# Ranking the experts over all pairs, a reordered schedule, regrouped last sums and fewer waits in a three-layer attention and expert kernel

## The chip, the cores and the metric

One core of a Trainium2 chip runs the kernel. The metric is the device time of one execution in microseconds. The engines are named as in the profile: PE is TensorE's matmuls, PEld its weight loads, DVE is VectorE, ACT is ScalarE, POOL is GpSimd, and SP is SyncE, which only starts DMAs here. A letter q behind a name (SPq) is that engine's sequencer.

## The reference

Four images of 64 channels and 16x16 points (256 tokens each) go through three layers, each with a residual; softmax, layer norm and gelu are the usual ones:

```python
q, k, v = Wq@x+bq, Wk@x+bk, Wv@x+bv                # layer 0, on channels, per image
x = gamma * (v @ softmax(q.T @ k).T) + x
t = tokens(x)                                      # (4, 256, 64)
t = t + attention(ln(t), heads=4, head_dim=16)     # layer 1
y = ln(t)                                          # layer 2: 8 experts, hidden 128
logits = y @ gate_w + gate_b
probs = softmax(logits)
vals, idx = top_k(probs, 2)                        # ties: the lower index first
out = t + sum_e w_e * (gelu(y @ W1[e] + b1[e]) @ W2[e] + b2[e])   # w_e = prob if chosen, else 0
```

## The kernel before, in words

The program is written by engine. Each engine goes through a list of named steps in the table `ORDER`, strictly in turn; a step is a name and a number, as `scores1:2`. A step waits on semaphores for its inputs and counts one up for its outputs. Nothing else orders the work, so a step that waits holds up all that stands behind it in its engine's list.

Layer 0 has the steps `qk`, `v1`, `logits`, `probs` and `values` on TensorE (per pair of images or per image). The logits' maxima are reduced on VectorE (`logits`, line 388), the exponentials are ScalarE's (`expo`), TensorE transposes them (`probs`, line 584), ScalarE copies the transposes out (`probs`, line 312), and `values` (line 593) multiplies them with v. VectorE divides and adds the residual, and takes mean and variance (`stat0`, `aggr0`). GpSimd makes rstd from the variance in two instructions (lines 263 and 265), VectorE normalises (`xn0`), TensorE transposes (line 602), and ScalarE copies that out.

Layer 1 projects (`proj`, lines 611 and 612; `projv`, line 620). Eleven steps `cross:0` to `cross:10` compute scores. `cross:n` does two things in one: up to n = 7 the scores of image n // 2, head pair n % 2 (line 652, into the PSUM tile `s_banks`), and from n = 3 on, three steps behind, the transposed scores, shifted by their maxima, of number n - 3 (line 654, into `st_banks`). VectorE reduces the scores to their maxima (`scores0`, `scores1`, line 438, 1024 elements a partition), TensorE transposes the maxima (`shift`, line 632), VectorE adds them to q (line 442). ScalarE takes the exponentials of `st_banks` (`softmax0`, `softmax1`, line 331), `mix` (line 669) multiplies with v, ScalarE copies (`ocopy`), `attend` transposes back and VectorE divides (line 448) and adds (`t2`). `stat1`, `aggr1`, `xn1` are the second norm.

Layer 2 works in two halves of two images. `glogits` (line 686) gives the gate's logits. VectorE adds the bias and subtracts the maximum (`gshift`, lines 463 to 467). ScalarE takes exponentials (`gshift`, line 339); as the neighbours are gelu, the table of functions is changed for it and back. `gpick` (lines 472 to 494) finds the two chosen experts with ten instructions on 32 elements, sums, divides and writes the weights into `cw` with four more, each value twice in adjacent groups of eight rows, once for a rounded high and once for a low part. TensorE transposes (`gweights`, line 694), ScalarE masks (line 343) and VectorE subtracts (line 498). `spread` (line 719) copies the weights over the channels, `cwb` (line 357) copies that out of PSUM. `up` (line 706) is one pair of experts' first matmul with gelu on ScalarE (`up`, line 349), `down` (line 744) the second for the pair, and `scale` (line 507; line 510 for a half's last pair, in two instructions) multiplies with the weights on VectorE. `ystart` (lines 729 to 732) puts the biases and the residual into a bank. At the end of a half GpSimd adds the scaled results of three pairs (`ysum`, lines 277 and 280), VectorE adds the two parts of that sum and the bank (`ybase`, lines 516 to 518) and the last pair (`yend`, lines 524 and 526), and SyncE stores.

`heat` is a matmul on zeros (line 752) that only keeps TensorE working. PSUM banks are handed on by `take`, which waits until the former user's reader is done:

```python
def take(bank, sem_, value):
    if bank in released:
        pe.wait_ge(*released[bank])
    released[bank] = (sem_, value)
```

Of the kernel before, what the change touches and what calls it, by code (L numbers as in the profile page):

```python
# [13 lines left out]
ALU = mybir.AluOpType  # L14
# [24 lines left out]
LAG = 3  # L39
LN_EPS = 1e-5  # L40
# [10 lines left out]
B_KEY = B_GB + TH * E  # L51
B_END = B_KEY + TH * E

# [7 lines left out]
        heat:0 qk:0 v1:0 logits:0 qk:1 v1:1 heat:0 probs:0 heat:0 heat:0 probs:1 heat:0 values:0 heat:0 heat:0  # L61
        heat:0 heat:0 values:1 logits:1 heat:0 xn0:0 heat:0 heat:0 projv:0 proj:0 heat:0 probs:2 xn0:1 heat:0
        cross:0 values:2 heat:0 cross:1 proj:1 probs:3 heat:0 shift:0 cross:2 xn0:2 heat:0 heat:0 heat:0
        values:3 cross:3 proj:2 projv:1 heat:0 heat:0 heat:0 shift:1 cross:4 xn0:3 heat:0 heat:0 proj:3 projv:2
        cross:5 mix:0 cross:6 attend:0 heat:0 shift:2 heat:0 mix:1 cross:7 heat:0 attend:1 projv:3 cross:8
# [4 lines left out]
        q1:0 expo:0 expo:1 probs:0 q1:1 probs:1 xn0:0 expo:2 expo:3 k2:0 q2:0 xn0:1 probs:2 q2:1 k2:1 probs:3  # L70
        xn0:2 softmax0:0 k2:2 q2:2 xn0:3 softmax1:0 q2:3 k2:3 softmax0:1 ocopy:0 softmax1:1 ocopy:1 softmax0:2
        softmax1:2 xn1:0 xn1:1 softmax0:3 ocopy:2 gshift:0 softmax1:3 up:0 ocopy:3 up:1 up:2 gweights:0 up:3
        up:4 cwb:0 up:5 xn1:2 cwb:1 up:6 up:7 xn1:3 cwb:2 cwb:3 up:8 gshift:1 up:9 up:10 gweights:1 up:11 up:12
        cwb:4 cwb:5 up:13 cwb:6 cwb:7 up:14 up:15""",
    "vector": """
        k1:0 v1:0 logits:0 logits:1 k1:1 v1:1 values:0 stat0:0 aggr0:0 values:1 xn0:0 stat0:1 logits:2 aggr0:1
        logits:3 v2:0 xn0:1 scores0:0 values:2 stat0:2 aggr0:2 scores1:0 xn0:2 shift:0 scores0:1 values:3
        stat0:3 scores1:1 v2:1 aggr0:3 shift:1 xn0:3 scores0:2 v2:2 scores1:2 scores0:3 attend:0 shift:2 t2:0
        stat1:0 aggr1:0 scores1:3 attend:1 t2:1 v2:3 stat1:1 xn1:0 aggr1:1 shift:3 xn1:1 gshift:0 gpick:0
        attend:2 t2:2 stat1:2 aggr1:2 attend:3 t2:3 gweights:0 stat1:3 xn1:2 aggr1:3 xn1:3 scale:0 gshift:1  # L80
        gpick:1 scale:1 scale:2 gweights:1 scale:3 ybase:0 scale:4 scale:5 yend:0 scale:6 scale:7 ybase:1 yend:1""",
    "gpsimd": """
        fill:0 gamma:0 selround:0 stat0:0 b2split:0 stat0:1 stat0:2 stat0:3 stat1:0 stat1:1 stat1:2 stat1:3
# [4 lines left out]
def step_order():  # L88

    return {engine: [(step.split(":")[0], int(step.split(":")[1])) for step in steps.split()] for engine, steps in ORDER.items()}  # L90


def program(nc, xp_d, xt_d, vecs, rowv_d, wqk_d, wv_d, ident_d, w_attn, w1_d, w2_d, sel_d, b2_d, out):
    with ExitStack() as ctx:
# [52 lines left out]
        key1, key2 = sb("key1", [P, 2, TH, E]), sb("key2", [P, 2, TH, E])  # L147
        pick1, pick2, pick = (sb(f"pick{i}", [P, 2, TH, E]) for i in range(3))
        second, picked = sb("second", [P, 2, TH, E]), sb("picked", [P, 2, TH, E])
        gmax, gsum, grec, kmax1, max2, kmax2 = (sb(f"g{i}", [P, 2, TH]) for i in range(6))  # L150
# [6 lines left out]
        ysum, base = sb("ysum", [P, 2, 2, 2, N]), sb("base", [P, 2, 4, N])  # L157
# [29 lines left out]
        ysum_ready, start_ready, start_read, res_ready, stored, dve_step = sems("ysum_ready", "start_ready", "start_read", "res_ready", "stored", "dve_step")  # L187
# [45 lines left out]
        def _(pool):  # L233

# [19 lines left out]
            def selround(_):  # L254
                pool.wait_ge(in_sel, 16)
                nc.gpsimd.tensor_copy(sel_r[:], sel[:]).then_inc(sel_rounded, 1)

            def stat(ln, b):

                if ln == 0 and b == 0:  # L260
                    pool.wait_ge(half_set, 1)
                pool.wait_ge(var_ready[ln], b + 1)
                nc.gpsimd.tensor_scalar(var_eps[:, ln, b, :], mv[:, ln, b, :, 1], LN_EPS, None, ALU.add).then_inc(eps_added[ln], 1)  # L263
                pool.wait_ge(eps_added[ln], b + 1)
                nc.gpsimd.tensor_tensor(rstd[:, ln, b, :], var_eps[:, ln, b, :], minus_half[:], ALU.pow).then_inc(rstd_ready[ln], 1)  # L265

            def b2split(_):

                pool.wait_ge(in_b2, 16)
                nc.gpsimd.tensor_copy(b2_hi[:], b2[:]).then_inc(b2_rounded, 1)  # L270
                pool.wait_ge(b2_rounded, 1)
                nc.gpsimd.tensor_tensor(b2_lo[:], b2[:], b2_hi[:], ALU.subtract).then_inc(b2_split, 1)

            def ysum_add(hf):

                pool.wait_ge(ye_ready, hf * (EP + 1) + 2)
                nc.gpsimd.tensor_tensor(ysum[:, hf, 0], ye[:, hf, 0], ye[:, hf, 1], ALU.add).then_inc(ysum_ready, 1)  # L277
# [567 lines left out]
```

## Time and profile before

| | us |
|---|---|
| median of 3 runs | 81.67 (81.41 to 82.01) |
| profiled execution | 82.07 |
| its span in the profile | 80.3 |
| mean granted clock of TensorE | 0.989 |

The times are those of the whole execution on the device; the span goes from the first to the last recorded instruction. Busy times in the profile, of the span: PE 69.7 us, PEld 41.3, DVE 48.5, ACT 41.1, POOL 17.5. Matmuls overlap one another, so that a step's length is read from the start of one to the start of the next.

### The profile page before, as it was taken

The page shows a single profiled execution, that of the slowest core. Times are in us where ns is not written, and L with a number is a line of the kernel's source. Part 1 is how long each engine was busy: PE and PEld are TensorE (multiplying, and loading weights), DVE is VectorE, ACT ScalarE, POOL GpSimd, SP SyncE. Part 2 cuts the span into 40 slices and gives each one's busy share as a digit, 9 for nine tenths or more (in the row PEclk, how much of TensorE's full clock was granted, in tenths as well). Part 3 has the DMA queues.
Part 4 walks back from the last instruction along what each step waited for, and adds up shares of the span by engine and source line. Part 5 has one row for each costly group of instructions (what it writes and reads, how often), then busy time and mean ns, then how long its engine had stood idle before and what let it go on. Part 6 is the DMA issues. An engine that isn't in the chain of part 4 may idle for free.

```text
span 80.3 us, 1476 instructions
## 1 busy us (share of the span) xinstructions
PE 69.7 (87%) x508; PEld 41.3 (51%) x513; DVE 48.5 (60%) x159; ACT 41.1 (51%) x74; POOL 17.5 (22%) x35
## 2 busy tenths in 40 slices
PE   4999999899799998996899999999989979999300
PEld 1477886555756764653557637344455335544100
DVE  1004906981986696542869525898418692699680
ACT  1420680097033162753533645998978999646000
POOL 7370301640040004000030400004400029006600
PEclk9999999999999999999999999999999999999995
DMA  0899300000000000000000000000000000000101
GB/s 21 221 255 311 130 0 0 0 0 0 8 0 0 4 0 0 0 0 8 0 0 0 0 8 0 4 0 0 0 0 0 0 8 0 0 0 0 65 0 65
DMA packets 2166, 2.23 MB, mean 28 GB/s; under 512 B 368, under 2 KB 1648, under 8 KB 2160
## 3 DMA queue, kind: packets, MB, share of 16 engines
q1 hardware_dynamic: 1872, 1.95, 8.1%
q10 hardware_dynamic: 288, 0.20, 0.8%
q8 instruction: 4, 0.07, 0.3%
q14 instruction: 2, 0.02, 0.1%
HBM read 1.88 MB, written 0.26 MB: 27 GB/s over the span
## 4 chain that ended last, share of the span: by engine, by line
PE 59%; DVE 19%; issue 8%; ACT 6%; POOL 2%; POOLq 2%; DVEq 0%
PE s_banks L652 8%; PE bank L752 6%; PE bank L744 5%; PE st_banks L654 5%; DVE nm_pad L438 5%; PE bank L669 4%; ACT p2t L331 4%; PE bank L593 4%; PE bank L757 3%; PE bank L602 3%; DVE xn L422 3%; PE s_banks L706 3%; DVE ye L507 3%; PE st_banks L584 2%; PE bank L706 2%
## 5 line engine op out<-in xcount | busy, mean ns | idle before, releaser
L438 DVE TENSOR_REDUCE nm_pad<-s_banks 128x4 f32<-128x1024 f32 x8 | 9.8, 1226 | 5.9 <-PE s_banks L652 5.9
L331 ACT ACTIVATE p2t<-st_banks 128x1024 f32<-128x1024 f32 x8 | 8.2, 1025 | 6.9 <-PE st_banks L654 6.9
L263 POOL TENSOR_SCALAR var_eps<-mv 128x2 f32<-128x2 f32 x8 | 1.8, 222 | 39.4 <-DVE mv L415 39.4
L652 PE MATMUL s_banks<-k,q 32*128 32x256 f32 x64 | 9.1, 399 | 1.4 <-DVE nm_pad L438 1.2
L706 PE MATMUL s_banks<-xs,w 64*128 64x512 f32 x22 | 9.4, 636 | 0.0
L654 PE MATMUL st_banks<-q2n,k 32*128 32x256 f32 x64 | 9.1, 399 | 0.1
L752 PE MATMUL bank<-warm 128*128 128x512 bf16 x26 | 8.7, 390 | 0.2 <-issue 0.2
L744 PE MATMUL bank<-hid,w 128*64 128x256 f32 x64 | 8.5, 391 | 0.0
L317 ACT COPY xs<-bank 128x256 f32<-128x256 f32 x8 | 3.0, 373 | 9.7 <-PE bank L602 9.7
L652 PEld LDWEIGHTS s_banks<-k,q 32*128 32x128 f32 x64 | 5.8, 184 | 3.3 <-issue 2.6
L349 ACT ACTIVATE hid<-s_banks,vec 128x512 f32<-128x512 f32 x11 | 7.4, 691 | 0.0
L422 DVE TENSOR_SCALAR xn<-t,mv,rstd 128x128 f32<-128x128 f32 x16 | 5.0, 356 | 2.3 <-POOL rstd L265 2.2
L744 PEld LDWEIGHTS bank<-hid,w 128*64 128x64 f32 x64 | 3.9, 136 | 4.9 <-issue 2.1
L654 PEld LDWEIGHTS st_banks<-q2n,k 32*128 32x128 f32 x64 | 5.7, 184 | 0.5 <-ACT p2t L331 0.5
L265 POOL TENSOR_TENSOR rstd<-var_eps,minus_half 128x2 f32<-128x2 f32 x8 | 5.7, 710 | 0.7
L357 ACT COPY cwb<-st_banks 128x512 f32<-128x512 f32 x8 | 4.4, 591 | 2.4 <-PE st_banks L719 2.4
L706 PE MATMUL bank<-xs,w 64*128 64x512 f32 x10 | 5.5, 629 | 0.0
L277 POOL TENSOR_TENSOR ysum<-ye 128x512 f32<-128x512 f32 x2 | 2.7, 1326 | 11.9 <-DVE ye L507 11.9
L507 DVE TENSOR_TENSOR ye<-bank,cwb 128x512 f32<-128x512 f32 x6 | 3.9, 683 | 1.6 <-PE bank L744 1.6
L306 ACT ACTIVATE p<-s_banks,nmax 128x256 f32<-128x256 f32 x8 | 3.1, 472 | 3.0 <-DVE nmax L388 3.0
L669 PE MATMUL bank<-p2t,v 128*32 128x256 f32 x64 | 4.3, 384 | 0.4 <-ACT p2t L331 0.4
L593 PEld LDWEIGHTS bank<-v,p1t 128*128 128x128 f32 x32 | 4.0, 191 | 1.2 <-issue 0.8
(105 smaller groups left out, 125.4 us busy)
## 6 DMA issues: line engine op xcount, KB each, us to landing
w<-in_w SPq DMA_DIRECT2D x2, 256.0 KB, 5.0
xp<-in_xp SPq DMA_DIRECT2D x2, 128.0 KB, 2.8
xt<-in_xt SPq DMA_DIRECT2D x1, 256.0 KB, 3.8
sel<-in_sel SPq DMA_DIRECT2D x1, 256.0 KB, 4.7
out<-res SPq DMA_DIRECT2D x2, 128.0 KB, 1.7
rowv<-in_rowv SPq DMA_DIRECT2D x1, 129.0 KB, 3.0
wqk<-in_wqk ACTq DMA_DIRECT2D x1, 128.0 KB, 2.8
wa<-in_w_attn SPq DMA_DIRECT2D x1, 100.0 KB, 4.5
```

Source lines behind the costliest of these rows:

```text
L331: nc.scalar.activation(p2t[:, hp, b % PRING], st_banks[:], ACT.Exp, scale=DH ** -0.5).then_inc(p2t_ready[hp], 1)
L349: nc.scalar.activation(hid[:, k % HRING, :], z_bank(k), ACT.Gelu, bias=col(V_B1 + k % E)).then_inc(hid_ready, 1)
L422: ins = nc.vector.tensor_scalar(xn[:, ln, b, t], (t1[:, b], t2_of(b))[ln][:, t, :].unsqueeze(1).to_broadcast([P, 2, C]), mv[:, ln, b, t, 0 ...
L438: nc.vector.tensor_reduce(nm, s_banks[:], AX_X, ALU.max, negate=True).then_inc(nmax2_ready[hp], 1)
L507: nc.vector.tensor_tensor(ye[:, hf, e], y_bank(i), gates, ALU.mult).then_inc(ye_ready, 1)
L593: last = nc.tensor.matmul(bank_misc[:, t * CV:(t + 1) * CV], p1t[:, b % PRING, j, rows(t)], v1[:, b // 2, j, b % 2, :], start=(j == 0), st ...
L652: last_s = nc.tensor.matmul(s_banks[:, h, t, :], q2[head(hp, h), b, rows(t)], k2[head(hp, h), b, :], start=True, stop=True, tile_position= ...
L654: last_st = nc.tensor.matmul(st_banks[:, h, t, :], k2[head(shp, h), sb_, rows(t)], q2n[head(shp, h), sb_, :], start=True, stop=True, tile_ ...
L669: last = nc.tensor.matmul(bank_o[hd * 32:(hd + 1) * 32, 0:N], v2[:, b, j, hd, :], p2t[:, hd // 2, b % PRING, hd % 2, j, :], start=(j == 0) ...
L706: nc.tensor.matmul(z_bank(k), w1[side(s), e * HID:(e + 1) * HID], xs[side(s), 1, 2 * hf:2 * hf + 2, :].rearrange("p b n -> p (b n)"), star ...
L744: last = nc.tensor.matmul(y_bank(i)[side(b), r, :], w2[:, 2 * e + r, :], hid[:, (2 * i + r) % HRING, b * N:(b + 1) * N], start=True, stop= ...
L752: nc.tensor.matmul(bank_o[:], warm[:, 0:P], warm[:], start=True, stop=True)
```

## The change

It has five parts.

The lists in `ORDER` are another order of the same steps, with one new step (`ythird:1`) and 34 `heat` where there were 31. Of the moves, on TensorE: `logits:1` ahead of `values:1`; `values:2` ahead of `cross:0`; `cross:5` ahead of `projv:2` and `proj:3`; `values:3` ahead of three heats; `ystart:0` behind `glogits:1`; `up:5` behind `gweights:1`; `down:3` ahead of `spread:2`; `ystart:1` and `up:6` as below.

```diff
-        heat:0 shift:3 heat:0 heat:0 xn1:0 cross:9 heat:0 xn1:1 mix:2 glogits:0 cross:10 up:0 mix:3 attend:2
-        up:1 attend:3 gweights:0 up:2 spread:0 ystart:0 xn1:2 up:3 xn1:3 down:0 spread:1 glogits:1 up:4 down:1
-        up:5 down:2 gweights:1 up:6 spread:2 down:3 down:4 down:5 spread:3 up:7 down:6 down:7 ystart:1""",
+        heat:0 qk:0 v1:0 logits:0 heat:0 qk:1 v1:1 probs:0 heat:0 heat:0 probs:1 heat:0 values:0 logits:1
+        values:1 heat:0 heat:0 heat:0 heat:0 heat:0 probs:2 xn0:0 heat:0 heat:0 projv:0 proj:0 values:2 cross:0
+        xn0:1 heat:0 heat:0 proj:1 cross:1 xn0:2 probs:3 heat:0 heat:0 heat:0 shift:0 cross:2 values:3 heat:0
+        cross:3 proj:2 projv:1 heat:0 heat:0 shift:1 cross:4 heat:0 heat:0 heat:0 heat:0 xn0:3 cross:5 projv:2
+        proj:3 mix:0 cross:6 heat:0 heat:0 shift:2 attend:0 mix:1 cross:7 heat:0 attend:1 projv:3 cross:8 heat:0
+        shift:3 heat:0 heat:0 heat:0 xn1:0 cross:9 heat:0 xn1:1 mix:2 glogits:0 cross:10 up:0 mix:3 attend:2
+        gweights:0 up:1 attend:3 spread:0 up:2 heat:0 xn1:2 up:3 spread:1 heat:0 xn1:3 down:0 glogits:1 ystart:0
+        up:4 down:1 down:2 gweights:1 up:5 down:3 spread:2 down:4 down:5 up:6 ystart:1 spread:3 up:7 down:6
+        down:7""",
```

On ScalarE `gshift:1` moves from behind `up:8` to ahead of it. On VectorE `aggr0:3` moves ahead of `scores1:1`, `values:2` with its statistics ahead of `scores0:0`, `ybase:1` ahead of `scale:6`; the list ends `yend:0 ybase:1 scale:6 ythird:1 scale:7 yend:1`. On GpSimd `b2split:0` moves ahead of `stat0:0`.

The ten instructions that pick the experts become three: all differences of pairs of a token's logits, their comparison with a small table that breaks ties, and the sum, which is each expert's rank. The rank is compared with 2 in the instruction that multiplies with the exponentials.

```diff
-                link(nc.vector.scalar_tensor_tensor(key1[:, hf], d[:, hf], 0.0, vec_te(B_KEY), ALU.is_ge, ALU.mult))
...
-                link(nc.vector.tensor_tensor(pick[:, hf], pick1[:, hf], pick2[:, hf], ALU.add))
+                link(nc.vector.tensor_tensor(ahead[:, hf], lg[:, hf].unsqueeze(2).to_broadcast([P, TH, E, E]),
+                                             lg[:, hf].unsqueeze(3).to_broadcast([P, TH, E, E]), ALU.subtract))
+                link(nc.vector.tensor_tensor(beaten[:, hf].rearrange("p t e f -> p t (e f)"), ahead[:, hf].rearrange("p t e f -> p t (e f)"),
+                                             rowv[:, B_TIE:B_END].unsqueeze(1).to_broadcast([P, TH, E * E]), ALU.is_ge))
+                link(nc.vector.tensor_reduce(rank[:, hf], beaten[:, hf], AX_X, ALU.add))
```

The gate's rows in `cw` are laid out anew, the two images beside each other and the low parts 32 rows further, so that two instructions write them where four did; the mask, `sel` and `b2` follow that layout. The table that rode in `rowv` grows by 32 columns (16 KB).

In the last half GpSimd adds only two pairs, then adds the two parts of its sum itself (`yfold`, also in the first half), and VectorE adds the third pair in a step of its own, `ythird`. `ybase` is two instructions instead of three.

```diff
+                if hf == 0:
...
+                    nc.gpsimd.tensor_tensor(ysum[:, hf, 1], ysum[:, hf, 0], ye[:, hf, 2], ALU.add).then_inc(ysum_ready, 1)
...
+                nc.gpsimd.tensor_tensor(yfold[:, hf], ysum[:, hf, 1 - hf, 0], ysum[:, hf, 1 - hf, 1], ALU.add).then_inc(yfolded, 1)
...
+            def ythird(hf):
...
+                link(nc.vector.tensor_tensor(base[:, hf, 2, :], base[:, hf, 1, :], ye[:, hf, 2, 0, :], ALU.add))
+                nc.vector.tensor_tensor(base[:, hf, 3, :], base[:, hf, 2, :], ye[:, hf, 2, 1, :], ALU.add).then_inc(third_added, 1)
```

Every engine keeps a list of what it has already waited for, and leaves out a wait for a semaphore's value that an earlier wait in its own list covers. In several steps the waits change places, so that the one for the likely last input comes last; `cross` now waits for `st_banks` and the shifted q first and for `s_banks` at the end.

```diff
+def unseen():
+    seen = {}
+    def fresh(sem_, value):
+        new = not SKIP_KNOWN or seen.get(sem_.name, 0) < value
+        seen[sem_.name] = max(value, seen.get(sem_.name, 0))
+        return new
+    return fresh
...
-                if bank in released:
+                if bank in released and fresh(*released[bank]):
                     pe.wait_ge(*released[bank])
```

## Rows read from the trace of the kernel before

**Rows 1.** Chain of waits of the whole span, shares by engine.

```profile
PE 59%; DVE 19%; issue 8%; ACT 6%; POOL 2%; POOLq 2%; DVEq 0%
```

**Rows 2.** Stretches of eight us: length, then busy (count) PE, PEld, DVE, ACT, POOL; clock; DMA.

```profile
64.00:72.00 8.00, 7.49 (x52) 3.68 (x50) 5.58 (x17) 6.25 (x11) 2.55 (x2) 1.00 0.01 2
72.00:80.30 8.30, 2.89 (x22) 1.40 (x20) 5.20 (x11) 1.52 (x3) 2.64 (x2) 0.89 0.09 32
```

**Rows 3.** Timeline, the end.

```profile
72.19 1.38 POOL L277 TENSOR_TENSOR ysum<-ye 128x512 f32<-128x512 f32 x1 [3.88 <-DVE ye L507]
...
72.48 1.38 DVE L526 TENSOR_TENSOR res<-base,ye 128x256 f32<-128x256 f32 x1
...
73.77 0.68 DVE L507 TENSOR_TENSOR ye<-bank,cwb 128x512 f32<-128x512 f32 x1
...
75.89 0.42 DVE L516 TENSOR_TENSOR base<-ysum 128x256 f32<-128x256 f32 x1 [0.78 <-POOL ysum L280]
...
77.73 0.43 DVE L526 TENSOR_TENSOR res<-base,ye 128x256 f32<-128x256 f32 x1
```

**Rows 4.** The chain in order of time: start, length, what.

```profile
15.51 0.14 issue
...
19.05 1.09 PE s_banks L652 x8
...
26.62 1.00 PE bank L593 x8
...
34.31 0.43 PE s_banks L652
...
36.72 0.46 issue
...
39.57 1.07 PE bank L669 x16
...
48.72 1.08 PE st_banks L654 x8
...
52.44 1.05 PE bank L706 x2
...
67.85 2.98 PE bank L744 x24
```

**Rows 5.** Timeline, 16 to 34: start, length, engine, line, instruction [idle before, releaser].

```profile
19.13 0.59 ACT L312 COPY p1t<-st_banks 128x512 f32<-128x512 f32 x1
...
25.66 1.23 DVE L438 TENSOR_REDUCE nm_pad<-s_banks 128x4 f32<-128x1024 f32 x1 [0.65 <-PE s_banks L652]
...
31.96 1.22 DVE L438 TENSOR_REDUCE nm_pad<-s_banks 128x4 f32<-128x1024 f32 x1
```

**Rows 6.** Timeline, 56 to 58.2, TensorE.

```profile
56.12 0.39 PE L729 MATMUL bank<-cwt,b_hi 128*128 128x256 f32 x1
...
56.68 0.38 PE L602 MATMUL bank<-ident,xn 128*128 128x128 f32 x2
...
56.99 1.13 PE L706 MATMUL s_banks<-xs,w 64*128 64x512 f32 x4
```

**Rows 7.** Timeline, second gate.

```profile
60.14 0.51 PE L686 MATMUL s_banks<-wa,xs 64*128 64x8 f32 x8
...
61.64 0.69 ACT L349 ACTIVATE hid<-bank,vec 128x512 f32<-128x512 f32 x1 [0.22 <-PE bank L706]
...
62.34 1.28 ACT L339 ACT_TABLE_LOAD   x1
...
63.64 0.23 ACT L339 ACTIVATE ex<-d 128x32 f32<-128x32 f32 x1
...
65.66 0.44 PE L694 MATMUL bank<-ident,cw 128*128 128x128 f32 x2 [0.51 <-DVE ye L507]
```

**Rows 8.** Groups by line: busy, mean ns of one, idle before.

```profile
L272 POOL TENSOR_TENSOR b_lo<-b,b_hi 128x128 fp32r<-128x128 f32 x1 | 0.5, 454 | 0.1
...
L474 DVE TENSOR_TENSOR pick<-key,g 128x32 f32<-128x32 f32 x2 | 0.4, 192 | 0.1
```

More of the change, by code:

```diff
@@ L60 @@
     "tensor": """
[L61 to L65, printed above, removed]
@@ L75 @@
-    "vector": """
[L76 to L81, printed above, removed]
+        heat:0 qk:0 v1:0 logits:0 heat:0 qk:1 v1:1 probs:0 heat:0 heat:0 probs:1 heat:0 values:0 logits:1
@@ new lines @@
+        gweights:0 up:1 attend:3 spread:0 up:2 heat:0 xn1:2 up:3 spread:1 heat:0 xn1:3 down:0 glogits:1 ystart:0
+        up:4 down:1 down:2 gweights:1 up:5 down:3 spread:2 down:4 down:5 up:6 ystart:1 spread:3 up:7 down:6
+        down:7""",
+    "scalar": """
+        q1:0 expo:0 expo:1 probs:0 q1:1 probs:1 expo:2 xn0:0 probs:2 expo:3 q2:0 k2:0 xn0:1 q2:1 k2:1 xn0:2
+        probs:3 softmax0:0 k2:2 q2:2 softmax1:0 xn0:3 softmax0:1 q2:3 k2:3 ocopy:0 softmax1:1 ocopy:1 softmax0:2
+        softmax1:2 xn1:0 xn1:1 softmax0:3 ocopy:2 gshift:0 softmax1:3 up:0 ocopy:3 gweights:0 up:1 up:2 up:3
+        cwb:0 up:4 cwb:1 xn1:2 up:5 up:6 up:7 xn1:3 cwb:2 cwb:3 gshift:1 up:8 gweights:1 up:9 up:10 up:11 cwb:4
+        cwb:5 up:12 up:13 cwb:6 cwb:7 up:14 up:15""",
@@ new lines @@
+    "vector": """
+        k1:0 v1:0 logits:0 logits:1 k1:1 v1:1 values:0 stat0:0 aggr0:0 logits:2 values:1 xn0:0 stat0:1 logits:3
+        aggr0:1 v2:0 xn0:1 values:2 stat0:2 aggr0:2 scores0:0 xn0:2 scores1:0 shift:0 scores0:1 values:3 stat0:3
+        aggr0:3 scores1:1 v2:1 shift:1 xn0:3 scores0:2 scores1:2 v2:2 scores0:3 shift:2 attend:0 t2:0 stat1:0
+        aggr1:0 scores1:3 attend:1 v2:3 t2:1 stat1:1 xn1:0 aggr1:1 shift:3 xn1:1 gshift:0 gpick:0 attend:2 t2:2
+        stat1:2 gweights:0 aggr1:2 attend:3 t2:3 stat1:3 xn1:2 aggr1:3 xn1:3 scale:0 gshift:1 gpick:1 scale:1
+        scale:2 gweights:1 scale:3 ybase:0 scale:4 scale:5 yend:0 ybase:1 scale:6 ythird:1 scale:7 yend:1""",
@@ L82 @@
     "gpsimd": """
-        fill:0 gamma:0 selround:0 stat0:0 b2split:0 stat0:1 stat0:2 stat0:3 stat1:0 stat1:1 stat1:2 stat1:3
+        fill:0 gamma:0 selround:0 b2split:0 stat0:0 stat0:1 stat0:2 stat0:3 stat1:0 stat1:1 stat1:2 stat1:3
         ysum:0 ysum:1""",
@@ L146, in program @@
         ex, d2 = sb("ex", [P, 2, TH, E]), sb("d2", [P, 2, TH, E])
[L147 to L150, printed above, removed]
+        ahead, beaten = sb("ahead", [P, 2, TH, E, E]), sb("beaten", [P, 2, TH, E, E])
+        rank, picked = sb("rank", [P, 2, TH, E]), sb("picked", [P, 2, TH, E])
+        gmax, gsum, grec = (sb(f"g{i}", [P, 2, TH]) for i in range(3))
         cw = sb("cw", [P, 2, T, 2, C])
@@ L290, in _ @@
             nc.scalar.preload_act_table(ACT.Exp)
-            act.wait_ge(in_vec, 16)
+            if fresh(in_vec, 16):
+                act.wait_ge(in_vec, 16)
             def col(v, n=P):
@@ new lines, in yend @@
+            def yend(hf):
+                if hf == 0 and fresh(start_read, 1):
+                    dve.wait_ge(start_read, 1)
+                if hf == 1 and fresh(third_added, 1):
+                    dve.wait_ge(third_added, 1)
+                if fresh(ye_ready, (hf + 1) * (EP + 1) - 1):
+                    dve.wait_ge(ye_ready, (hf + 1) * (EP + 1) - 1)
+                link(nc.vector.tensor_tensor(base[:, hf, 4, :], base[:, hf, 1 + 2 * hf, :], ye[:, hf, EP - 1, 0, :], ALU.add))
+                if fresh(ye_ready, (hf + 1) * (EP + 1)):
+                    dve.wait_ge(ye_ready, (hf + 1) * (EP + 1))
+                nc.vector.tensor_tensor(res[:, hf, :], base[:, hf, 4, :], ye[:, hf, EP - 1, 1, :], ALU.add).then_inc(res_ready, 1)
@@ L533, in _ @@
                          shift=shift, attend=attend, t2=residual,
-                         gshift=gshift, gpick=gpick, gweights=gweights, scale=scale, ybase=ybase, yend=yend)
+                         gshift=gshift, gpick=gpick, gweights=gweights, scale=scale, ybase=ybase, ythird=ythird, yend=yend)
             for kind, which in order["vector"]:
@@ L809 @@
     for s in range(2):
-        for b in range(2):
-            row = s * C + b * 2 * E + E
-            vecs[row:row + E, V_LO] = 1
+        vecs[s * C + HR:s * C + HR + 2 * E, V_LO] = 1
     ones_row = np.zeros((H, HR), f32)
@@ L821 @@
     rowv[:, B_V2:B_GB] = a["L1_attn_bv"]
-    for t in range(TH):
-        rowv[:, B_GB + t * E:B_GB + (t + 1) * E] = a["L1_ffn_gate_b"]
-        rowv[:, B_KEY + t * E:B_KEY + (t + 1) * E] = np.arange(E, 0, -1)
+    rowv[:, B_GB:B_TIE] = np.tile(a["L1_ffn_gate_b"], TH)
+    first = np.arange(E)[None, :] < np.arange(E)[:, None]
+    rowv[:, B_TIE:B_END] = np.where(first, f32(0), np.finfo(f32).tiny).astype(f32).reshape(E * E)
     ident = np.eye(P, dtype=f32)
@@ L830 @@
         for e in range(E):
-            row = (e % 2) * C + b * 2 * E + e
-            sel[[row, row + E], e // 2, b * C:(b + 1) * C] = 1
-        b2[b * 2 * E:(b + 1) * 2 * E, b * C:(b + 1) * C] = twice(a["L1_ffn_b2"])
+            row = (e % 2) * C + b * E + e
+            sel[[row, row + HR], e // 2, b * C:(b + 1) * C] = 1
+        for r in range(2):
+            b2[r * HR + b * E:r * HR + (b + 1) * E, b * C:(b + 1) * C] = a["L1_ffn_b2"]
     sel = sel.reshape(P, EP * P)
```

342 lines of the change are left out of this document (211 added, 131 removed).

## The prediction

> **What bounds the kernel now.** I read the chain of work that ended last first, by engine, then the stretches of eight microseconds, then the chain in order of time, then the timeline around the second gate and at the end. By engine the chain is TensorE's for 59% and VectorE's for 19% [rows 1]. The stretches say where: from 64 to 72 TensorE is busy 7.49 of 8 us, while after 72 it has 2.89 us left and VectorE has 5.20 [rows 2]. So for seventy microseconds the order of TensorE's queue, with what it waits for, sets the time, and the last six are VectorE's. TensorE's busy time contains `heat` steps, which only fill; a step in front of it is late only if the queue or a wait in the queue makes it late. The granted clock is at its upper level (1.00 in the stretch 64 to 72), so steps are priced as they stand.
>
> The profiled execution took 82.07 us with a span of 80.3; the median shown is 81.67, that is 0.40 less. I work in the span, where the last add of VectorE ends at 78.16 [rows 3], and what follows it (the store and the end) I leave as it is.
>
> **Part A, the order of the attention stages and the waits left out.** Two places of the chain are told apart.
>
> First, `cross:3` (attention scores of image 1, second head pair). Now TensorE runs three heats, then `values:3` at 26.62, and only then `cross:3`, from about 27.6 [rows 4]. The reduce that `cross:3` needs (its PSUM banks) ends at 25.66 + 1.23 = 26.89 [rows 5]. In the new order `values:3` stands ahead with one heat behind it, and the three heats are gone from that place. `cross:3` can start when that reduce is done, plus one wait's passage, 0.14 us (the issue piece before the first transposes [rows 4]): 27.05. Gain 0.5.
>
> Second, `cross:5` and `cross:6`. Now GpSimd's rstd of image 3 leads to `xn0:3`, that to the projections, and these stand ahead of `cross:5`, which starts at 34.31 [rows 4]. The new order computes that variance before `scores1:1` (one reduce, 1.23 us, earlier), and puts `projv:2` and `proj:3` behind `cross:5`. Then `cross:5` waits for the reduce that ends at 31.96 + 1.22 = 33.18 [rows 5], and starts at 33.4. Then come itself (1.1, as `cross:10`), the two projections (estimated at 0.55 each, for half as many matmuls) and `mix:0` (1.07, as `mix:1`) [rows 4], so `cross:6` starts at 36.7 at best instead of 36.72 + 0.46 = 37.18 [rows 4]. Gain 0.5. The 0.46 there is also what the dropped and re-sorted waits act on: after the wait that mattered came four that were already true, (0.46 - 0.14) / 4 = 0.08 each. Where the queue arrives late anyway they only shorten issue gaps. I count 0.1 for them beside these two places.
>
> The later attention steps keep their spacing; there the queue is the same but for single heats. Part A: -1.1 at `cross:10`, which now begins at 48.72 [rows 4]. Bounds: 0, if the waits only move, and -1.5, the two places' bare distances (0.6 and 0.9).
>
> **Part B, from `cross:10` to the second gate's logits.** `ystart:0` (56.12 to 56.68, 0.56 us [rows 6]) leaves the queue ahead of `glogits:1`, and two heats come in, which take part of it back. The first gate's weights come earlier (below), so a little waiting goes as well. I take -0.3, about half of `ystart`; ends 0 and -0.5.
>
> **Part C, the second gate.** Now the logits' matmuls end at 60.65 and the transposes of the weights start at 65.66 [rows 7]: 5.0 us. ScalarE sits on this: it does `up:8` (61.64, 0.69), then the table load (62.34, 1.28) and the exponential (63.64, 0.23), and VectorE has finished its ten short picks of 0.19 us before that [rows 7, 8]. The change sends `gshift:1` ahead of `up:8`. New path, with short instructions at 0.19 and a gap of some 0.03: rest of `scale:0` 0.15 (an estimate: it starts when `down:0` ends, half a microsecond before the logits); bias, maximum and shift 0.7; table load and exponential 1.5; sum, product and reciprocal 0.55; two weight products instead of four 0.35; `scale:1` 0.68; hand-over 0.15: 4.1. Under the 1.5 of ScalarE lie the three wide instructions on 256 elements. No such instruction is in the trace; an add over 128x256 took 0.42 [rows 3], so with gaps 1.35, just hidden. Ends: 0.19 for a short one [rows 8] and 0.68 for 128x512 [rows 3]. At 0.68 they overrun the cover by 0.6. TensorE has 3.7 us of work meanwhile (`ystart:0`, `up:4`, `down:1`, `down:2`), so it is nearly the bound too. Part C: -0.9, ends -0.3 and -1.1. On the first gate the same ten picks go (2.2 us for 1.35), but there TensorE has `up:0`, `mix:3` and `attend:2` to do, and VectorE is early: nothing beyond part B.
>
> **Part D, from there to the end.** Now 65.66 to 78.16: 12.5 us. In the new queue stand behind `gweights:1`, up to the end of `down:6`: transposes 0.44, `up:5`, `up:6`, `up:7` at 1.1 [rows 6], `down:3` to `down:6` at 2.98 / 3 = 1.0 [rows 4], two `spread` at 0.45 (estimated: four matmuls where a `down` has eight), `ystart:1` 0.56: 9.2. Then VectorE: `scale:6` 0.68, `ythird` two adds 0.9, `scale:7` 0.75, two adds 0.9: 3.2. Together 12.4, against 12.5: -0.1. So the shorter tail (the wait for GpSimd's second sum, to 75.89, and one add go [rows 3]) is paid back by the longer queue: `up:5` and `ystart:1` now stand in it.
>
> The cover here is GpSimd's. `scale:5` ends 5.0 + 0.7 after `gweights:1`, then the first sum takes 1.38 [rows 3] and the fold of its halves about 0.7: between 0.45 for 128x128 [rows 8] and 1.38 for twice the size; I take the value near the first, scaled by the size. `ybase:1` stands ahead of `scale:6` in VectorE's queue and waits for the fold; it is over at 5.7 + 0.05 + 1.38 + 0.05 + 0.7 + 0.92 = 8.8, which is 0.4 before `down:6`. With a fold of 1.38 `scale:6`, and the end, slip by 0.3. Bounds of D: -0.4 and +0.7.
>
> One row speaks of the two engines' memory: the add of the first half's result took 1.38 us instead of 0.43, and ended when GpSimd's sum beside it had [rows 3]. The Trainium skill ("SBUF — State Buffer", section "SBUF: two separate sides") says that a VectorE instruction with two SBUF inputs and a GpSimd one that reads SBUF exclude each other for a whole instruction. By it the fold may also overtake that add, and `ybase:1` starts 0.3 later; by the row alone it doesn't. Either stays inside the 0.4.
>
> Without cost: the other gate row layout (the same transposes and mask, other rows), the tie table (16 KB more in one load, needed first by the gates), `b2split` before the first statistics (GpSimd idles there; its two short instructions no longer meet `xn0:0`). I give these -0.1 to +0.1 and count none.
>
> **Sum.** -1.1 - 0.3 - 0.9 - 0.1 = -2.4. The profiled execution would take 82.07 - 2.4 = 79.67, a median 0.40 less: 79.3 us. All good ends give -3.5 (78.2 us), all bad ends +0.4 (82.1 us).
>
> **Rivals.**
> 1. The front brings nothing: A and B are zero since whatever is drawn forward waits for the next reduce. For it: the reduces follow each other in a ring (matmuls, reduce, matmuls), and a ring doesn't shorten by order alone. Against: the two places above wait for something outside the ring. Then C and D remain, -1.0: 80.7 us.
> 2. The gate comes earlier and TensorE's queue eats it: 3.7 us of work stands ahead of `gweights:1`, 9.2 behind. If the halves of each `up` are granted their banks apart, as in the first half's `up:1` now (a half alone takes 1.05 [rows 4], both together 1.13 [rows 6]), each of four `up` costs 0.5 more. That takes 2.0 of the 2.4: 81.3 us, no change. Against: in the new order each `up` has another step ahead of it, in which both banks come free.
> 3. Slower: `values:2` now stands ahead of `cross:0`. It needs the copy of `probs:2`, which today starts at 19.13 and ends at 19.72 [rows 5]; `cross:0` runs at 19.05 [rows 4] without it. `logits:1` is drawn ahead of `values:1` and some 1.9 earlier, which with the reduce, the exponentials and the transposes between should bring that copy's end to 17.1, in front of TensorE's arrival at 17.7. It decides at 17.7: if the copy isn't early, at today's time, `cross:0` starts at 21.1, 2.1 later, and the ring carries this to the end: +2.1 - 0.5 - 1.3 = +0.3, 82.0 us; without the second gain of A 82.5.
> 4. The waits left out do nothing, since the queue reads them while the array works: 0.1 less gain, inside the forecast.
>
> **How the numbers follow.** Forecast 0.72, first rival 0.12, second 0.08, third 0.08. The range from 78.2 to 81.3 takes the good ends on one side, the first and second rival on the other, and leaves the third out. About 1% (0.8 us) is what a measurement of this kernel can tell from no change, so faster means below 80.85. The forecast's own spread lies below that almost wholly (0.70), the first rival for its greater part (0.10): 0.80 faster. No change: the second rival and rests of the others, 0.13. Slower: 0.07.
>
> **What would show it.** In the profile after: `cross:10` starting near 47.6 (A); the second gate's matmuls ending near 59.3 (B); ScalarE's exponential ahead of `up:8`, wide VectorE instructions of about 0.42, the weights' transposes near 63.3 (C); `down:6` as what `scale:6` waits for, no wait for GpSimd behind it, and the last add near 75.8 (D). Wrong would be: `cross:0` waiting for ScalarE's copy, VectorE waiting for the fold in front of `scale:6`, wide instructions of 0.6 us or more, or a last add after 77.

## The result and the profile after

The kernel after took 77.5 us (median of 4 runs, 77.11 to 78.09) beside 81.81 for the kernel before on the same chip: ratio 0.9485, interval 0.94 to 0.9571. The forecast was 79.3 with a range from 78.2; 4.3 us were gained, not 2.4. Times compared below are of executions in the faster of two states; five of the ten executions of one run, `exp_behind`, and its profile fell into the slower one, with a lower granted clock.

The profiled execution took 78.09 us with a span of 76.3. Set beside the four parts of the prediction (places from the two timelines):

| part | before | after | measured | predicted |
|---|---|---|---|---|
| A: `cross:10` starts | 48.72 | 46.90 | -1.82 | -1.1 |
| B: from there to the end of `glogits:1` | 11.93 | 11.47 | -0.46 | -0.3 |
| C: from there to `gweights:1` | 5.01 | 3.64 | -1.37 | -0.9 |
| D: from there to the end of the last add | 12.50 | 12.14 | -0.36 | -0.1 |
| sum: last add's end | 78.16 | 74.15 | -4.01 | -2.4 |

All four steps have the right sign and each is too small. The shares of the chain, by engine, against [rows 1]:

```profile
PE 65%; DVE 18%; POOL 6%; issue 3%; ACT 3%; POOLq 1%; DVEq 0%
```

The share "issue", time in which the engine waited for nothing that the profile shows, fell from 8% to 3%; by the chain's line shares it is 7.8% of 80.3 and 3.4% of 76.3, that is 6.3 and 2.6 us. That is a first hint, no more: the waits are not its only cause, as the runs show. The chain in order of time shows where; the rows answer to those of [rows 4]:

```profile
25.17 1.24 DVE nm_pad L502
26.41 0.04 issue
26.45 0.48 PE s_banks L752
...
30.73 1.24 DVE nm_pad L502
31.96 0.14 issue
32.10 0.45 PE s_banks L752
...
34.32 1.00 PE bank L772 x16
35.32 0.13 issue
35.45 0.45 PE s_banks L752
```

These are `cross:3`, `cross:5` and `cross:6`. The first two follow straight upon a reduce of the scores (L502): `cross:3` at 26.45 and `cross:5` at 32.10, as Part A said that they would, 0.6 and 1.3 earlier than its 27.05 and 33.4. `cross:6` no longer follows a reduce (the 0.46 at 36.72 [rows 4]) but `mix:0`, 0.13 behind it.

The timeline of the second gate, to be read beside [rows 7]:

```profile
57.76 0.61 PE L791 MATMUL s_banks<-wa,xs 64*128 64x8 f32 x8
...
58.47 1.28 ACT L384 ACT_TABLE_LOAD   x1
...
58.99 0.19 DVE L533 TENSOR_TENSOR d<-lg,g 128x32 f32<-128x32 f32 x1
...
59.10 0.42 DVE L539 TENSOR_TENSOR ahead<-lg 128x256 f32<-128x256 f32 x1
...
59.76 0.23 ACT L384 ACTIVATE ex<-d 128x32 f32<-128x32 f32 x1
...
60.01 0.42 DVE L543 TENSOR_REDUCE rank<-beaten 128x32 f32<-128x256 f32 x1
...
60.01 1.95 PE L859 MATMUL bank<-hid,w 128*64 128x256 f32 x16
...
60.15 1.28 ACT L397 ACT_TABLE_LOAD   x1 [0.16 <-PE s_banks L814]
...
60.46 0.19 DVE L547 TENSOR_REDUCE g<-ex 128x4 f32<-128x32 f32 x1
...
61.27 1.49 DVE L572 TENSOR_TENSOR ye<-bank,cwb 128x512 f32<-128x512 f32 x2
...
62.01 0.20 PEld L800 LDWEIGHTS bank<-ident,cw 128*128 128x128 f32 x2 [0.51 <-DVE ye L572]
```

The exponential needs `d`, which is done at 59.18; its table load started at 58.47, before `d` was begun. So the exponential is over at 59.99, and it is the three wide instructions (0.42 each, to 60.43) on which the sum at 60.46 follows. TensorE's `down:2` ends at 61.96, and the transposes' weight load at 62.01 was released by `scale:1` on VectorE: the two paths come out alike, so C had little more to give.

The end, beside [rows 3]:

```profile
67.73 1.39 POOL L302 TENSOR_TENSOR ysum<-ye 128x512 f32<-128x512 f32 x1 [2.26 <-DVE ye L572]
...
68.02 1.39 DVE L605 TENSOR_TENSOR res<-base,ye 128x256 f32<-128x256 f32 x1
...
69.20 0.80 POOL L311 TENSOR_TENSOR yfold<-ysum 128x256 f32<-128x256 f32 x1
...
70.11 0.42 DVE L583 TENSOR_TENSOR base<-bank,yfold 128x256 f32<-128x256 f32 x1 [0.70 <-POOL yfold L311]
...
71.01 0.69 DVE L572 TENSOR_TENSOR ye<-bank,cwb 128x512 f32<-128x512 f32 x1
...
73.72 0.43 DVE L605 TENSOR_TENSOR res<-base,ye 128x256 f32<-128x256 f32 x1
```

VectorE does wait for the fold (0.70 ahead of L583), and `scale:6` at 71.01 follows upon `ybase:1` without a gap. Part D had said no wait for GpSimd; what such a wait was worth, one run below tells.

### The profile page after: what moved, and what is told of

Its sections match the earlier page's. It is cut to its first block, busy times and chain, and to the rows that moved or that the text cites. A ratio compares the mean times of both kernels' runs of the same rounds, so it can differ in the third digit from the quotient of the medians.

```text
span 76.3 us, 1389 instructions
## 1 busy us (share of the span) xinstructions
PE 69.7 (91%) x516; PEld 40.9 (54%) x516; DVE 46.7 (61%) x141; ACT 41.8 (55%) x74; POOL 17.8 (23%) x36
## 4 chain that ended last, share of the span: by engine, by line
PE 65%; DVE 18%; POOL 6%; issue 3%; ACT 3%; POOLq 1%; DVEq 0%
PE s_banks L752 11%; PE bank L867 8%; PE bank L772 5%; PE st_banks L754 5%; DVE ye L572 4%; PE bank L684 4%; PE bank L873 4%; POOL ysum L302 4%; DVE nm_pad L502 3%; PE bank L694 3%; PE s_banks L660 3%; PE bank L705 3%; ACT p2t L374 3%; PE bank L716 3%; PE st_banks L673 2%
## 5 line engine op out<-in xcount | busy, mean ns | idle before, releaser
L502 DVE TENSOR_REDUCE nm_pad<-s_banks 128x4 f32<-128x1024 f32 x8 | 9.8, 1222 | 5.0 <-PE s_banks L752 5.0
L867 PE MATMUL bank<-warm 128*128 128x512 bf16 x34 | 10.6, 389 | 0.0
L814 PE MATMUL s_banks<-xs,w 64*128 64x512 f32 x22 | 8.8, 632 | 0.0
L867 PEld LDWEIGHTS bank<-warm 128*128 128x128 bf16 x34 | 3.2, 102 | 4.1 <-issue 3.0
```

The source lines that it names most:

```text
L502: nc.vector.tensor_reduce(nm, s_banks[:], AX_X, ALU.max, negate=True).then_inc(nmax2_ready[hp], 1)
L814: nc.tensor.matmul(z_bank(k), w1[side(s), e * HID:(e + 1) * HID], xs[side(s), 1, 2 * hf:2 * hf + 2, :].rearrange("p b n -> p (b n)"), star ...
L867: nc.tensor.matmul(bank_o[:], warm[:, 0:P], warm[:], start=True, stop=True)
```

## The experiments

Between executions the first work moves by half a microsecond with the loads of the inputs. So beside the medians I compare, in each profiled execution, the time from the start of the first maximum of layer 0 (the first reduce on VectorE) to the end of the last add: 70.14 before (8.02 to 78.16), 66.18 after (7.97 to 74.15). The kernel after and the five runs below that share its steps up to the first gate's logits (`exp_behind`, `ten_picks`, `old_sums`, `load_held`, `early_fold`) reach the end of these logits 38.93 to 38.95 behind that reduce, so I read differences above 0.1. The medians scatter more: `skip_placed` has 78.09 beside 77.5 with nearly the same stretch.

| run | median, us | ratio to before (interval) | first reduce to last add | against |
|---|---|---|---|---|
| `waits_kept` | 78.8 | 0.9622 (0.9564 to 0.9679) | 67.16 | after +0.98 |
| `order_only` | 80.54 | 0.9821 (0.9748 to 0.9895) | 69.28 | before -0.86 |
| `code_only` | 80.61 | 0.9837 (0.9768 to 0.9906) | 68.98 | before -1.16 |
| `exp_behind` | 80.25 (of five) | 0.9812 (0.976 to 0.9865) | 69.85 | after +3.67, in part the clock |
| `skip_tensor` | 77.69 | 0.9507 (0.9426 to 0.9588) | 66.25 | after +0.07 |
| `skip_only` | 80.94 | 0.9899 (0.9798 to 1.0) | 69.43 | before -0.71 |
| `ten_picks` | 79.19 | 0.9676 (0.9603 to 0.975) | 67.28 | after +1.10 |
| `old_sums` | 79.06 | 0.9668 (0.959 to 0.9747) | 67.51 | after +1.33 |
| `skip_placed` | 78.09 | 0.9532 (0.9485 to 0.9579) | 66.27 | after +0.09 |
| `load_held` | 78.54 | 0.9601 (0.9543 to 0.9659) | 66.77 | after +0.59 |
| `early_fold` | 77.41 | 0.948 (0.9434 to 0.9525) | 66.20 | after +0.02 |
| `proj_ahead` | 79.24 | 0.9684 (0.9628 to 0.9741) | 67.39 | after +1.21 |
| `waits_cross` | 78.76 | 0.9635 (0.9556 to 0.9714) | 67.01 | after +0.83 |
| `waits_twice` | 82.53 | 1.012 (1.0063 to 1.0177) | 70.60 | after +4.42 |

`order_only`, `code_only`, `skip_only` and `exp_behind` differ from the kernel before by only 1 to 2% in their medians; what is read from the first three rests on the stretch, in one profile each. The medians of `ten_picks`, `old_sums`, `load_held`, `waits_cross` and `skip_placed` lie 0.3 to 0.7 above the times that their expectations gave.

### The parts apart: the waits kept, the lists alone, the code alone

`waits_kept` is the kernel after with every wait written out (259 on TensorE's queue before, 122 after, 262 here); `order_only` is the kernel before with the new lists, but the old order at the end; `code_only` is the kernel after with the old lists.

```diff
-SKIP_KNOWN = True
+SKIP_KNOWN = False
```

> The kernel after with every wait put back in (the order of the waits within a step stays as in the kernel after). Theory 1 (the gain is the order and the early table load; the waits left out only shorten issue gaps): 77.5 + 0.1 to 0.4, at most 77.9 us; cross:10 no more than 0.3 later than in the kernel after (46.90). Theory 2 (the part of the gain of the front that I had not counted, 0.7 us, is the waits: each costs TensorE's queue some 0.05 to 0.08 us wherever the queue is the bound): 78.2 us or more, with cross:10 at 47.6 or later, growing evenly along the span.

> The kernel before with the new lists alone (old picks, old gate rows, old last sums behind scale:7, all waits). Theory 1: cross:10 about 0.3 later than in the kernel after, that is near 47.2, since the front has nothing but order and waits; the second gate pays for ten picks in the open, about 0.9; the last sums as before; 81.8 - 2.7 = about 79.1 us. Theory 2: cross:10 at 47.7 or later, 79.8 us or more.

> The kernel after with the old lists (the new last sums added at the place of the old ones). Theory 1: the front gains little, 0.2 to 0.4 at cross:10 (48.72 before); the second gate keeps its wait for ScalarE, since the exponential stands behind up:8, so the three wide instructions gain nothing there but the two weight products fewer (0.2); the last half saves one GpSimd sum on the path; together 81.8 - 1.0 = about 80.8 us. Theory 2: cross:10 1.0 or more earlier than before, 80.2 us or less.

Written out again, the covered waits cost 0.98, of it 0.91 ahead of the end of the first gate's logits: the second theory of `waits_kept`, though not evenly along the span. The prediction's 0.1 was for the dropped and the re-sorted waits together, and that is less: `order_only` reaches the end of these logits 39.48 behind the first reduce and the kernel after 38.93, a gain of 0.55. Up to there the lists alone give 1.22 (40.70 before; 0.23 of it ahead of the first score reduce); the two places of Part A show in the steps between the score reduces, where the one to the reduce of `cross:3` is 0.35 shorter and the one to that of `cross:5` 0.79, of which the next gives back 0.31 (`order_only` against before). By `cross:10` and by time `order_only` and `code_only` bear out neither theory wholly: `order_only` starts it at 47.40, between the two, with a time of the second, and `code_only` starts it 1.3 earlier than before, as the second says, with a time near the first.

The parts do not add up: alone the lists are worth 0.86 and the code 1.16, together 3.96. The second gate (from the logits' end to `gweights:1`) takes 4.71 with the lists alone, 4.94 with the code alone and 3.64 with both, where it took 5.01 before; what follows takes 13.32, 12.26 and 12.14, where it took 12.50.

### Which engine, and the waits alone

`skip_tensor` leaves covered waits out on TensorE alone, `skip_only` is the kernel before with nothing but covered waits left out.

```diff
 # skip_tensor: ScalarE, VectorE, GpSimd
-            fresh = unseen()
+            fresh = lambda *_: True
```

> The kernel after, with waits left out in TensorE's list alone (122 waits there as in the kernel after, where keeping all gives 262); the 16 of ScalarE and 9 of VectorE are back. Theory W (what the left-out waits give is TensorE's queue): 77.5 to 77.8 us, glogits of the first half ending at 46.9 to 47.1. Rival (each engine's share counts, for the chain passes through all of them): 78.0 us or more, marks half way to those with all waits kept (47.7).

> The kernel before with the covered waits left out and nothing else: old order, old order of the waits within each step, old picks, old sums. Theory W: TensorE passes 259 waits in the kernel before and 122 here, so the first half's gate logits end 1.1 to 1.4 earlier than before (48.73), like in the run with the new code in the old order (47.39), and the time is 80.3 to 80.9 us. Rival (the order of the waits within a step, the likely last one at the end, is what brings it): end at 48.2 or later, 81.3 us or more.

It is TensorE's queue: with the other engines' waits back, the stretch is 0.07 longer, which is not to be told from nothing. In the old order, and with the old places within the steps, the waits are worth 0.71, all of it ahead of the end of the first gate's logits; I had expected 1.1 to 1.4 there.

### Fewer waits still, and more

`skip_placed` leaves out 17 more; `waits_cross` puts 34 back, in `cross` alone; `waits_twice` writes every wait of TensorE's queue two times.

```diff
 # waits_cross, in cross(n): each of its seven waits, known or not
-                    if fresh(q2n_ready, sb_ + 1):
+                    if known(q2n_ready, sb_ + 1):
 # waits_twice, for every wait of TensorE
+            def twice(sem_, value):
+                once(sem_, value)
+                once(sem_, value)
```

> The kernel after, with more waits left out on TensorE's queue: those too that a later wait on the same engine's list covers by that list's order (17 of the 122 that are left). Theory (each wait in TensorE's queue costs time although it is long met; 140 fewer were worth 0.98 us): 17 more are worth about 0.1, so 77.3 to 77.5 against 77.5 for the kernel after, at most 0.3 faster. Rival (what was gained came from a few places that are already bare): 77.5 to 77.7, no difference.

> The kernel after, with the covered waits on TensorE's queue put back in the steps cross alone (34 of the 140; all of them are met by the time). If every covered wait costs the same (0.98 for 140, so 0.007 each): from the first reduce to the last add 0.2 longer, time 77.6 to 77.8. If the price is paid where TensorE's queue stands at the edge of its work, and that is ahead of the score products: 0.5 to 0.9 longer, 78.0 to 78.4, with rows of issue ahead of the score products.

> The kernel after, with every wait of TensorE's queue written, none left out, and each of them twice (524 where the kernel after has 122): the second of a pair is met by the first. If a wait has a price by itself: 402 more cost two to three times what 140 cost, so 2 to 3 us from the first reduce to the last add, time 79.5 to 80.5. If what was saved is not the number of waits but some of them that were not met in time: as the run with all waits kept, 78.5 to 79.0.

The 34 waits of `cross`, put back, cost 0.83 of the 0.98; the eight score reduces lie 20.91 apart, first to last, where the kernel after has 20.11. So waits do not cost alike: 0.024 each here, next to nothing for the other hundred, and nothing to be had from 17 more. And `waits_twice` shows that a wait which is met costs: the second of each pair is met by the first, and 262 more make 3.44 against `waits_kept`, 0.013 each on the whole; the time is above that of the kernel before. My number for it (2 to 3, where 4.42 against the kernel after was measured) was too low. Its chain at the places shown above:

```profile
26.73 1.24 DVE nm_pad L502
27.97 0.45 issue
28.43 0.45 PE s_banks L758
...
37.28 1.00 PE bank L778 x16
38.28 0.64 issue
38.93 0.45 PE s_banks L758
```

And that of `waits_cross`, for `cross:3` and `cross:6`:

```profile
25.36 1.24 DVE nm_pad L502
26.60 0.24 issue
26.84 0.45 PE s_banks L762
...
35.02 1.00 PE bank L782 x16
36.02 0.24 issue
36.26 0.45 PE s_banks L762
```

The step `cross:6` writes 4 waits in the kernel after, 7 in `waits_cross` and 14 in `waits_twice`, and begins 0.13, 0.24 and 0.64 after the end of `mix:0`: 0.04 to 0.06 for each. The trace records many of these waits as instructions by themselves on TensorE's sequencer (EVENT_SEMAPHORE, engine PEldq): 37 in the kernel after, 53 in `waits_cross`, 101 in `waits_kept` and 264 in `waits_twice`. Most of them take 0.05 us, and within a step one starts 0.11 behind the other. For `cross:3` it is 1, 7 and 14 waits for 0.04, 0.24 and 0.45 behind the reduce, and 0, 2 and 4 such records lie between the reduce's end and the step; its other waits do not show in this gap.

### The second gate

`exp_behind` puts `gshift:1` behind `up:8` again in ScalarE's list; `ten_picks` has the ten old picking instructions in place of the three; `load_held` keeps the table load from running ahead:

```diff
                 if hf == 1:
+                    nc.scalar.copy(held[:], d[:, hf, 0, 0:1])
```

> The kernel after with the second exponential of the gate behind up:8 again. Theory 1 (the table load runs as soon as ScalarE comes to the step, ahead of the wait for the shifted logits, so that its 1.28 us are off the path when it comes first): the gate's transposes, at 62.01 in the kernel after, come 1.0 to 1.6 later (up:8 first waits for TensorE's up:4, then takes 0.7, then the load 1.28), and the time is 78.2 to 78.9 us. Rival (TensorE's own queue, down:1 and down:2, is the bound of the transposes, and the place of the exponential hardly counts): 77.5 to 77.8 us.

> The kernel after with the ten short instructions of the kernel before in place of the three wide ones (new gate rows and their two products kept). Theory: as ScalarE's table load runs ahead of the shifted logits, nothing covers the picks on the second gate, and its transposes come 2.2 - 1.3 = 0.9 later than at 62.01; what follows is moved by as much: 78.3 to 78.5 us. Rival (TensorE's queue of down:1 and down:2 ends hardly earlier than the picks, so that the three wide ones are longer than they need be): 77.5 to 77.9 us.

> The kernel after, with a one-element copy on ScalarE that waits for the second half's shift, put ahead of the exponential, so that the exponential's table load can't start before the shift is there; the copy's result isn't used. Theory (the load of 1.28 us ran 0.7 ahead of the shift's end, and that is what bared the three wide operations): the exponential about 1.0 later, the wide operations then beside the load, the copy of the second gate weights 0.5 to 0.7 later, time 78.0 to 78.2. Rival (where the load stands does not matter, since VectorE's picks set the time): within 0.2 of the kernel after, 77.4 to 77.7.

`load_held` measured what was expected in the stretch (0.59), though its median, 78.54, is above the 78.0 to 78.2 given. Its timeline:

```profile
59.18 0.19 ACT L386 COPY held<-d 128x1 f32<-128x1 f32 x1 [0.77 <-DVE d L536]
59.38 1.28 ACT L387 ACT_TABLE_LOAD   x1
...
60.67 0.23 ACT L387 ACTIVATE ex<-d 128x32 f32<-128x32 f32 x1
...
61.00 0.19 DVE L550 TENSOR_REDUCE g<-ex 128x4 f32<-128x32 f32 x1 [0.61 <-ACT ex L387]
...
62.55 0.33 PE L803 MATMUL bank<-ident,cw 128*128 128x128 f32 x1 [0.62 <-DVE ye L575]
```

Now VectorE waits 0.61 for the exponential, the wide instructions are hidden, and from the logits (58.33) to the transposes 4.22 us pass, near the 4.1 of Part C. With the load running ahead it is 3.64. `ten_picks` then costs its full length, 1.10 at `gweights:1` as at the end, a little more than the 0.9 expected; 0.11 of it lies ahead of the second gate's logits already. `exp_behind` tells nothing clear: not only did the exponential come later (62.19), but its neighbour, the copy of the masked weights, ran under the exponential's table, and gelu's load came only behind that copy, at 65.04. I had not counted that, and the time lay outside what both theories gave. Nor is its 3.67 of one cause: 2.06 of it stand at `gweights:1`. TensorE had no work from 61.98 to 64.07, and from 65 to 67 its granted clock was 0.50 (the 1.2 GHz level); the eight matmuls of `down:3`, from 66.41, took 1.81, where the kernel after has 1.08. From 68 on the clock was 1.00 again.

### The last sums

`old_sums` goes back to the three pairs on GpSimd and the old end; `early_fold` gives GpSimd three adds of 256 columns for the last half, the first beginning as soon as `scale:4` is done.

```diff
 # early_fold, hf == 1
+                    nc.gpsimd.tensor_tensor(ysum[:, 1, 0, 0], ye[:, 1, 0, 0], ye[:, 1, 0, 1], ALU.add).then_inc(ysum_ready, 1)
...
+                    nc.gpsimd.tensor_tensor(ysum[:, 1, 0, 1], ysum[:, 1, 0, 0], ye[:, 1, 1, 0], ALU.add).then_inc(ysum_ready, 1)
...
+                    nc.gpsimd.tensor_tensor(yfold[:, 1], ysum[:, 1, 0, 1], ye[:, 1, 1, 1], ALU.add).then_inc(yfolded, 1)
```

> The kernel after with the last sums as before (GpSimd adds three pairs in both halves, VectorE three instructions in ybase, ybase behind scale:7 in the last half). By the runs with either form (from scale:5's end to the last add 6.5 us in the kernel after, 7.5 with the old sums and the new order) the theory that the regrouping is worth what the ring of GpSimd and VectorE saves gives +1.0: 78.4 to 78.6 us. Rival, my part D (the end is set by down:6 and the adds behind it, which are as many): 77.5 to 77.8 us.

> The kernel after, with GpSimd's sums over the last half in three adds of 256 columns, not one of 512 and one of 256: the fold's first part starts while the sixth expert's product is still being written. Theory (scale:6 of the second half waits for the fold, whose end stood at 70.0): the fold ends 0.6 to 0.8 earlier, scale:6 is then bound by down:6 (about 70.9 less its own add), the end 0.1 to 0.3 earlier: 77.2 to 77.4. Rival (what three adds read collides with VectorE's products, which wait for GpSimd): 77.5 to 78.0, no gain or a loss.

`old_sums` is 1.33 slower (1.0 was expected), with `gweights:1` where it was: in the new order the regrouping is worth that much, and the longer queue behind `gweights:1` gives back 0.97 of it (1.33 - 0.36). `early_fold` gains nothing, a miss. Its timeline says why:

```profile
67.39 0.79 POOL L308 TENSOR_TENSOR ysum<-ysum,ye 128x256 f32<-128x256 f32 x1
...
67.62 0.84 DVE L617 TENSOR_TENSOR res<-base,ye 128x256 f32<-128x256 f32 x1
...
68.25 0.79 POOL L311 TENSOR_TENSOR yfold<-ysum,ye 128x256 f32<-128x256 f32 x1
...
70.46 0.69 DVE L584 TENSOR_TENSOR ye<-bank,cwb 128x512 f32<-128x512 f32 x1 [0.44 <-PE bank L871]
```

Counted from the first reduce (7.40 here) the fold ends 0.39 earlier (61.64, not 62.03), but `scale:6` begins at 63.06 as before (63.04): now it waits for TensorE's `down:6`. Fold and `down:6` bound it within 0.02 of each other. It is no faster than the kernel after.

### The place of `cross:5`

```diff
-        cross:3 proj:2 projv:1 heat:0 heat:0 shift:1 cross:4 heat:0 heat:0 heat:0 heat:0 xn0:3 cross:5 projv:2
-        proj:3 mix:0 cross:6 ...
+        cross:3 proj:2 projv:1 heat:0 heat:0 shift:1 cross:4 heat:0 heat:0 heat:0 heat:0 xn0:3 projv:2
+        proj:3 cross:5 mix:0 cross:6 ...
```

> The kernel after, with projv:2 and projv:3 ahead of cross:5 again, as in the kernel before; TensorE's list alone is changed, and no other move of the new order undone. Theory (this place is worth the 0.79 that the step to the sixth reduce got shorter in the run with the order alone, less the 0.31 given back one step later): 0.3 to 0.8 slower, 77.8 to 78.3, with the step from the fifth to the sixth reduce near 3.3 where the kernel after has 2.6. Rival (the two products fit beside the score reduces anyway): 77.4 to 77.7.

The step between the reduces is 3.88 where the kernel after has 2.56, and the loss is 1.21, more than I had said:

```profile
30.80 1.23 DVE L502 TENSOR_REDUCE nm_pad<-s_banks 128x4 f32<-128x1024 f32 x1 [0.19 <-PE s_banks L752]
30.84 1.02 ACT L374 ACTIVATE p2t<-st_banks 128x1024 f32<-128x1024 f32 x1 [1.33 <-PE st_banks L754]
...
31.98 0.37 ACT L356 COPY xs<-bank 128x256 f32<-128x256 f32 x1
32.41 0.54 PE L716 MATMUL bank<-wa,xs 64*128 64x64 f32 x3 [0.46 <-ACT xs L356]
...
33.48 0.48 PE L752 MATMUL s_banks<-k,q 32*128 32x256 f32 x1
```

The reduce that `cross:5` needs is done at 32.03. The projections ahead of it wait for a copy that stands behind the exponentials on ScalarE, to 32.35, and take another microsecond.

## Why the prediction was too small, step by step

**A, the order.** The mechanism was right at both places. In sum the lists gave 1.22 up to the first gate's logits, where 1.0 was predicted: 0.35 and 0.48 at the two places, and 0.23 ahead of the first score reduce, where nothing had been counted.

**A, the waits: the step that failed.** "I count 0.1 for them beside these two places", since elsewhere "they only shorten issue gaps". Measured: 0.98 for the dropped waits by themselves (`waits_kept`), on TensorE alone (`skip_tensor`), and 0.55 for dropped and re-sorted ones together, which is the term of the prediction. The row was there, and the price at its one place was near: 0.08 for a wait that was already true, from the 0.46 at 36.72 [rows 4], where the runs give 0.04 to 0.06. The error was to take the issue gaps as covered everywhere else. The steps `cross` run on TensorE's queue or straight behind a reduce, one after the other, so the 34 waits in them are paid in the time (0.83). The fourth rival, that the waits do nothing, is thereby out; its opposite, that they do much more, had not been given a case. The 8% of issue in the chain [rows 1] pointed to it without giving its price: `order_only`, with all its 262 waits, has 4.5%, and `waits_twice`, slower than the kernel before, 6.6%.

Of the 1.6 us by which the forecast fell short in the profile, this term is about 0.45, and the lists 0.2. Part C is 0.5, D 0.3 and B 0.2, so the waits are not the whole of the miss; C weighs as much.

One thing stays open. `waits_kept` is 0.36 longer up to the first gate's logits than `order_only`, with as many waits (262 on TensorE's queue) in the same order of steps there; in it the waits within a step stand in the new order. The new places alone seem to cost there, in steps four and six, and it is the leaving out that makes up for it. Why is not settled.

**B, a little mis-sized.** It was -0.46 for -0.3. The new lists alone, which move `ystart:0` out of the way, shorten this stretch by 0.14 (`order_only`), the new code with the old lists does nothing (`code_only`), and the three wide picking instructions are worth 0.10 of it (`ten_picks`). What the rest is stays open.

**C, an overlap that was wrong.** Two terms were off. "Table load and exponential 1.5", counted after the shift: the load did not wait for the shift, and the exponential was over 0.81 behind the shift's end at 59.18. And the three wide instructions were 0.42 each as priced, but not hidden; they became the path. Held behind the shift, the load gives 4.22 against the 4.1 of the sum, so the rest of that sum stood. The rows of before could not tell: there the load at 62.34 came straight behind `up:8` [rows 7], with the shift long done.

**D, mis-sized.** The total 12.4 measured 12.14: `scale:6` began 9.0 behind `gweights:1`, not 9.2, and 3.14 follow, not 3.2. "`down:6` as what `scale:6` waits for" was half right: the fold took 0.80, not 0.7, it and `down:6` end alike, and VectorE did wait for it ahead of `scale:6`, which the prediction had named as a sign of being wrong. The add of the first half's result took 1.39 beside GpSimd's sum of 1.39, and 0.84 beside one of 0.79 in `early_fold`, where it takes 0.43 alone, and each time it ended 0.3 behind that sum. The Trainium skill ("SBUF — State Buffer", section "SBUF: two separate sides") has a VectorE instruction with two SBUF inputs and a GpSimd one that reads SBUF exclude each other for a whole instruction; the traces agree with it there.

**The rivals.** The first (the front brings nothing) is out by `order_only`. The second (halves of `up` apart) is out: both halves of `up:4` start together (58.95 and 58.96). The third (`cross:0` waits for the copy of `probs:2`) decided at 17.7; the copy ended at 16.74, near the 17.1 that was worked out.

## What to carry to other kernels

Read the share "issue" in the chain of waits as a hint at a cost that can be cut: count the waits in each step of the engine that sets the time, and leave out those that an earlier wait of its own list covers, first in the steps that stand straight behind a release. Price what is removed at the places where the queue has no slack, and give the case that it is worth much more a chance of its own. Where two engines end a step within a tenth of each other, as fold and `down:6` do, speeding up one of them gains nothing.

## What was not expected of the hardware

- A wait on TensorE's queue that is met costs time: 0.04 to 0.06 us ahead of `cross:6`, and 3.44 us for 262 of them in one run; on the other engines leaving out 25 changed nothing that can be seen (0.07).
- ScalarE's table load for the exponential ran ahead of that instruction's wait: at 58.47, where the input was done at 59.18. Not every load does so: the next one, for gelu, started at 60.15, 0.07 behind TensorE's `up:4`, and 0.16 behind the exponential. The load took 1.28, and the exponential began 0.01 behind its end. The Trainium skill ("ScalarE: Activation LUTs", section "What ACT_TABLE_LOAD costs") states about 1283 ns for the load and about 1380 ns for a drain beside it; the load agrees, and the trace shows no drain between it and the exponential, so that by the measurement this change of table cost 1.3 us.
- A table load comes with the next instruction that needs it: in `exp_behind` a copy ran under the exponential's table, and gelu's load came behind that copy.
- TensorE's granted clock fell after a pause in one profile (`exp_behind`): no work from 61.98 to 64.07, then 0.50 from 65 to 67, and 1.00 from 68 on.
